# Order of TensorE work in a slot: value strips of two attentions put side by side

## The edit

Only TensorE's list changes, and only its order; no instruction is added or taken away. In each slot the first attention's values matmuls move from behind the projection piece to the slot's end, right ahead of the second attention's. Behind the four slots, the fifth projection piece (first half of the values' projection) moves from behind the last values groups to ahead of them.

```diff
@@ -735,8 +735,6 @@
                         adapter_transpose(a)
                     if pn is not None:
                         project(pn, g)
-                    if c1 is not None and g:
-                        values1(c1, g - 1)
                     if slot in up_in_slot:
                         up(up_in_slot[slot])
                     if slot in down_in_slot:
@@ -751,15 +749,17 @@
                         adapter_in(a)
                     if a is not None and g == 1:
                         adapter_out(a)
+                    if c1 is not None and g:
+                        values1(c1, g - 1)
                     if c2 is not None and g:
                         values2(c2, g - 1)
                     moe(step, g)
+                if pn is not None:
+                    project(pn, 4)
                 if c1 is not None:
                     values1(c1, NG - 1)
                 if c2 is not None:
                     values2(c2, NG - 1)
-                if pn is not None:
-                    project(pn, 4)
                 if a is not None:
                     y_transpose(a)
                 if c1 is not None:
```

## The program it belongs to

```python
x = x + attn1(cond(x, itype), Wq, Wk, Wv, Wo, bo)        # H = 16, DH = 64
y = adapter(x, ilang, W1, b1, W2, b2, gamma, beta)       # relu, residual, layernorm
u = y + attn2(layernorm(y, ln1_w), c_attn, c_proj)       # 16 heads of 8, causal
u = u + moe_mlp(layernorm(u, ln2_w), router_w, w1, w2)   # 8 experts, top 2, gelu
return x + u

# either attention, for each head h:
scores = q[h] @ k[h].T                # attn2: causal mask
p      = softmax(scores)              # over the keys
out[h] = p @ v[h]                     # the "values" matmuls
```

## The kernel as it stood

| | before |
|---|---|
| median of 3 runs | 376.84 us (376.31 to 377.21) |
| profiled execution, time / span | 376.26 us / 374.3 us |
| TensorE busy | 334.8 us (89%) |
| VectorE busy | 204.0 us (54%) |
| ScalarE busy | 195.6 us (52%) |
| GpSimd busy | 116.2 us (31%) |
| chain that ended last | PE 67%, DVE 16%, ACT 9%, issue 6%, DMA 1% |
| mean granted TensorE clock | 0.977 of full speed |

### Profiler output for the unedited kernel

How to read it: one execution, slowest core, us unless ns; L and a number is a source line. 1 busy time by engine, 2 the same in 40 slices (tenths; PEclk the granted TensorE clock), 3 DMA queues, 4 the chain that set the end, 5 groups by cost and what they waited for, 6 DMA issues and landing times.

```text
span 374.3 us, 7249 instructions
## 1 busy us (share of the span) xinstructions
PE 334.8 (89%) x2372; PEld 255.5 (68%) x2372; DVE 204.0 (54%) x604; ACT 195.6 (52%) x695; POOL 116.2 (31%) x171
## 2 busy tenths in 40 slices
PE   3999899999999889897998989987989877999986
PEld 2457867566887667685886867664677755788876
DVE  4602243625153956759377595868337673643653
ACT  1221123254654537287576875956565768683341
POOL 8000200012221244255536556464343522320100
PEclk9999999999999999999999999999598999899999
DMA  4995550510024014132131321304013130000000
GB/s 125 315 324 154 181 171 4 149 55 0 2 71 155 0 27 107 26 89 43 42 67 25 93 36 34 81 24 105 2 42 66 42 66 14 2 3 14 4 14 16
DMA packets 47657, 26.12 MB, mean 70 GB/s; under 512 B 22788, under 2 KB 44164, under 8 KB 47492
## 3 DMA queue, kind: packets, MB, share of 16 engines
q1 hardware_dynamic: 47188, 25.58, 25.0%
q10 hardware_dynamic: 432, 0.08, 0.1%
HBM read 21.97 MB, written 3.67 MB: 69 GB/s over the span
## 4 chain that ended last, share of the span: by engine, by line
PE 67%; DVE 16%; ACT 9%; issue 6%; DMA 1%; POOL 0%; ACTq 0%; DVEq 0%
PE bank L694 7%; PE bank L573 6%; PE bank L707 6%; PE bank L477 6%; PE bank L557 6%; PE bank L495 6%; PE bank L583 5%; PE bank L607 5%; PE bank L507 4%; PE bank L481 4%; DVE negmax L1037 3%; PE bank L560 3%; ACT prob L848 3%; DVE k L1053 2%; PE bank L598 2%
## 5 line engine op out<-in xcount | busy, mean ns | idle before, releaser
L1037 DVE TENSOR_REDUCE negmax<-bank 128x4 f32<-128x512 f32 x64 | 44.1, 690 | 46.5 <-PE bank L573 24.2
L402 POOL TENSOR_TENSOR prob<-prob,rinv 128x512 f32<-128x512 f32 x32 | 33.3, 1040 | 93.3 <-DVE rinv L1043 93.2
L848 ACT ACTIVATE prob<-bank,negmax 128x128 f32<-128x128 f32 x128 | 45.0, 364 | 25.5 <-DVE negmax L1037 25.5
L857 ACT ACTIVATE probT<-bank 128x512 f32<-128x512 f32 x64 | 37.7, 594 | 6.1 <-PE bank L583 5.9
L707 PE MATMUL bank<-hid_all,xTw 128*128 128x128 f32 x256 | 35.8, 287 | 1.0 <-ACT xTw L876 1.0
L573 PE MATMUL bank<-k,q 128*128 128x256 f32 x128 | 34.0, 388 | 2.9 <-ACT prob L848 2.8
L707 PEld LDWEIGHTS bank<-hid_all,xTw 128*128 128x128 f32 x256 | 33.0, 196 | 4.5 <-issue 2.2
L694 PE MATMUL bank<-sT,hid_all 128*128 128x256 f32 x128 | 33.6, 387 | 0.3 <-ACT xTw L876 0.3
L876 ACT ACTIVATE xTw<-bank 128x512 f32<-128x512 f32 x32 | 18.8, 597 | 27.3 <-PE bank L694 17.6
L973 DVE TENSOR_SCALAR hid_all<-bank 128x512 f32<-128x512 f32 x20 | 13.8, 691 | 33.9 <-PE bank L477 17.5
L1112 DVE SCALAR_TENSOR_TENSOR sT<-bank,wtok,sT 128x128 f32<-128x128 f32 x64 | 19.5, 345 | 23.5 <-PE bank L707 23.5
(11 more groups left out here) (149 smaller groups left out, 681.4 us busy)
## 6 DMA issues: line engine op xcount, KB each, us to landing
ew<-in_L_cond_expert_wi SPq DMA_DIRECT2D x8, 512.0 KB, 3.8
ew<-in_L_cond_expert_wo SPq DMA_DIRECT2D x8, 512.0 KB, 5.3
k_dram<-pieces SPq DMA_DIRECT2D x24, 96.0 KB, 1.7
ew<-q_dram SPq DMA_DIRECT2D x24, 96.0 KB
ew<-k_dram SPq DMA_DIRECT2D x24, 96.0 KB
hid_all<-in_L_ffn_w SPq DMA_DIRECT2D x1, 1024.0 KB, 4.9
sw<-in_L_cond_share_wi SPq DMA_DIRECT2D x3, 256.0 KB, 4.6
sw<-in_L_cond_share_wo SPq DMA_DIRECT2D x3, 256.0 KB, 5.5
```

The source lines that it names most:

```text
L402: g.tensor_tensor(part, part, rinv[t][b % 2][:, heads].unsqueeze(2).broadcast_to([P, HG, P]), ALU.mult).then_inc(norm_done[t], 1)
L848: last = a_(prob[t][b % 2][:, head, :], b_score[t][:, h * P:(h + 1) * P], ACT.Exp, bias=negmax[t][b % 2][:, head:head + 1], accum_out=rows ...
L857: a_(probT[t][m % 2][:, :, :], b_probT[t][:, :], ACT.Copy).then_inc(pT_done[t], 1)
L1037: v.tensor_reduce(negmax[t][b % 2][:, g * HG:(g + 1) * HG], b_score[t][:, :].rearrange("p (h k) -> p h k", h=HG), AX.X, ALU.max, negate=Tr ...
```

## Expected

TensorE was taken to set the pace in steps 5 to 8, VectorE for long stretches of steps 1 to 4. Terms 2.5 + 2.5 + 1.4 - 1.0 = 5.4 us, taken as 4.2 us, gave 372.6 us, range 368.0 to 377.0 us.

## On the chip

Run time went up by 1.1%.

| | before | after |
|---|---|---|
| median | 376.57 us (372.27 to 377.21, 4 runs) | 380.70 us (376.74 to 382.35, 4 runs) |
| ratio to before | | 1.011, 95% interval 1.0058 to 1.0161 |
| profiled execution, time / span | 376.26 / 374.3 us | 376.74 / 374.8 us |
| mean granted TensorE clock in it | 0.977 | 0.991 |

The change costs about 4 us. The two profiled executions lie only 0.5 us apart, because they did not have the same clock: the one of before holds a stretch at half speed that the one after does not, and the timed executions of after other than the profiled one (380.25, 381.15 and 382.35 us) had clocks of 0.986, 0.986 and 0.982. The traces have to be read by stretches at full clock.

What follows compares the result with a forecast made beforehand.

Steps and rivals of the forecast that it cites:

- Steps 1 to 4 I leave at zero: Steps 1 to 4, where VectorE sets the pace for long stretches: no gain or loss counted, 0 us.
- a gain of 4.2 us in steps 5 to 8: Steps 5 to 8, both attentions running: terms sum to 5.4 us, taken as 4.2 us for waits returning on ScalarE's exponentials.
- The price of the same move: Steps 5 and 6: output projection's wait for the second copy, no longer covered by the projection piece, loses 1.0 us in all.
- 17 changes from a narrow strip group to a full-width matmul: Steps 5 to 8, plus the adapter's matmul in seven steps: 17 exits saved at 0.15 us each, 2.5 us.
- the third values group's wait for the first output copy: Wait of 3.2 us for the first output half's copy: further transposes and scores hide about 2.5 us.
- the wait for the second attention's probabilities: Second attention's last group, wait of 2.1 us: the projection piece runs in that time in steps 5 and 6, gaining 1.4 us.
- up to 4 us more in its low end: Half speed behind the 1.64 us wait: a shorter wait may avoid the clock's fall, up to 4 us more gain.
- The rival told beside the forecast: All eight steps: later first-attention values stall VectorE's list, about 0.4 us a step, and the clock falls; 379.5 us, slower 0.13.

## Review

### Why the prediction was wrong

Forecast were 372.6 us and a faster kernel; measured were 380.7 us against 376.57, ratio 1.011 (1.0058 to 1.0161).

**The main cause.** The fifth projection piece of a step (first half of the values' projection), put ahead of the first attention's last values group, lengthened a chain that ran through VectorE. The piece must wait until VectorE has copied the keys out of the projection bank (TensorE waited 1.39 us for that in steps 2 and 3, 0.96 us before), and now the values group, its copy to `oT` and the output projection stand behind it. From the end of the key copies to the output projection it took 1.67 us before and 2.70 us after in step 3. The output projection came 0.85, 1.92 and 2.97 us later in steps 1, 2 and 3, and 4.35 us later in step 4. With the piece put back behind the first attention's last group and all else of the change kept, these steps took as long as before, and the kernel took 374.25 us, ratio 0.9958; with the piece moved alone it took 381.76 us, ratio 1.0129.

**The step that failed: "Steps 1 to 4 I leave at zero".** The prediction counted a gain of 4.2 us in steps 5 to 8, where TensorE sets the pace. It saw rightly that VectorE sets the pace in steps 1 to 4 for long stretches, and left them at zero, as if TensorE's order did not matter there. It does when an instruction that VectorE's list waits for is put behind one that waits for VectorE. Before, in steps 2 and 3, the piece ran beside VectorE's work, and nothing of TensorE stood between the key copies and the output projection. That term was a loss of 4.35 us, not 0: 2.97 us in steps 1 to 3 at full clock, and 1.38 us in step 4, of which about 1.0 us is the piece at half clock (2.08 us instead of 1.1). The price of the same move was seen, 0.5 us in each of steps 5 and 6, but only as a copy no longer covered; in steps 2 and 3 the whole piece (1.10 us) and the group (0.61 us) went into the chain. In steps 5 and 6 the wait for the copy was 0.27 us each.

**Steps 5 to 8: gains that were there and did not count.** The prediction took 2.5 us for 17 changes from a narrow strip group to a full-width matmul at 0.15 us each, 2.5 us for the third values group's wait for the first output copy, and 1.4 us for the wait for the second attention's probabilities, less 1.0 us for the second copy. The count of 17 is too high by four: it takes one change in each of seven steps for the adapter's narrow matmul joining a values group, but in steps 5 to 8 that matmul already stood right ahead of a narrow group of the second attention (in step 5 before, at 189.31 and 189.73 us), and three of the seven lie in steps 2 to 4, which were left at zero. Ten were saved in steps 5 to 8, 1.5 us.

The narrow groups side by side did save those changes of width: in the second slot of step 5, four transposes of the second attention, behind the projection piece instead of a values group, take 0.44 us instead of 0.59. The chain of waits after, step 5:

```profile
189.44 0.34 PE bank L621 x2
189.77 0.59 PE bank L583 x4
...
191.22 0.89 PE bank L557 x8
192.11 0.44 PE bank L583 x4
```

The first row of transposes (189.77) stands behind a narrow matmul of the adapter and still pays. The page "TensorEngine Tiling (Array Packing)" of the Trainium skill says, under "Key Properties", that a change of tiling mode drains TensorE. The trace agrees in so far as a change from narrow to full costs 0.15 us; a drain as such is not seen in it. But little of what was saved reached the end, and as little of the 2.5 and 1.4 us of hidden waits: with the values moved alone, steps 5 to 7 kept their length within 0.4 us, one way or the other. What limits them is again a loop through other engines. The same chain, later in that step (key copies and row maxima on VectorE, exponentials on ScalarE, then the scores):

```profile
195.80 0.81 PE bank L557 x8
...
196.78 0.68 DVE k L1053
...
197.48 0.69 DVE k L1053
...
199.97 0.70 DVE negmax L1037
...
200.97 1.25 ACT sw L848 x7
...
202.26 0.39 PE bank L641
```

From the end of the third projection piece of the step (192.42 us before, 196.61 after) to the last scores of the second attention it took 5.84 us before (198.26) and 5.65 us after (202.26). The values group had stood in that time, and moved out of it, it left a wait of 0.97 us in its place and came on top behind it: from those scores to the output projection it took 3.73 us before and 4.09 us after. So step 5 won 0.16 us ahead of the loop, 0.19 us in it, lost 0.36 us behind it, and came out even (23.64 and 23.65 us). The scores' waits for the exponentials went from 7.3 to 15.6 us in the kernel, and the kernel with the values moved alone, with 16.3 us of them, was faster than before (374.00 us, ratio 0.9935). The step that gained at full clock was step 8, 0.80 us: 19.35 us against 20.15 with the values in the old place, where the values' own wait of 1.64 us for the output copy is gone. (Step 6 won 0.15 us more with the values moved alone.) That is what there was of the 4.2 us forecast.

**The clock.** The prediction held up to 4 us more in its low end for the stretch at half speed behind that wait, 262 to 271 us in the trace before. With the wait gone the stretch is gone, in all four traces of kernels that move the values (two are of the change); but with the piece moved alone the wait of 1.64 us was still there and the step ran at full clock, so the link is not settled. It was worth about 2.4 us: 0.72 us in the length of step 8 and 1.7 us in the output projection behind it (3.72 against 2.02 us), by the comparison with a full-speed execution with the values in the same place. But other stretches fell: behind a wait of 1.86 us in step 4 the clock was 0.50 from 179 to 181 us, and so it fell behind the same wait (1.86 to 1.87 us) in each of the four traces that move the values; with the piece behind the first attention's last group this did not delay the output projection of step 4 (22.60 and 22.61 us, before 22.59). When the change was run again, three of four executions had a clock of 0.973 and took 382.79 to 385.40 us, where one at 0.995 took 378.29. Only the trace of the piece moved alone shows where such a loss can lie, behind the lengthened waits of steps 2 and 3; that it lay there in those three executions is argued, not shown.

**The rival told beside the forecast.** The prediction's way to a slower time gave 379.5 us, near the result. It had the right kind of mechanism (VectorE's list held up by an output copy that waits for later values), but it put the blame on the first attention's later values in all eight steps, about 0.4 us a step, and not on the projection piece. The values moved alone made the kernel faster, so the near number is luck.

### What to carry to other kernels

When one engine's order is changed where another sets the pace, ask of each pair that changes places: does the one now ahead wait for the pacing engine, and does the pacing engine wait for the one now behind? If both, the first goes into the chain, less what the pacing engine had to do meanwhile (here 1.10 us of the piece and 0.61 us of the group for a net 1.03 us in step 3), however small its share of the busy time. A wait that vanishes from one line may only have moved to the next: here the scores' waits doubled and the kernel with them was faster. So count what is won at a mark that comes once a step, not by lines of waits.

### What the runs showed of the hardware

The same wait does not always take TensorE's clock down. In steps 2 and 3 the same waits (1.39 us for the keys, then about half a microsecond for the copy) left the clock at 1.00 with the change run again, while with the piece moved alone it halved, from 2.4 to 1.2 GHz. The stretches 130 to 140 us and 140 to 145 us of that kernel, with the wait for the keys of step 2 in the first (length; busy us of TensorE, its weight loads, VectorE, ScalarE, GpSimd; granted clock; DMA share and GB/s):

```profile
130.00:140.00 10.00, 7.78 (x52) 5.39 (x53) 8.10 (x23) 4.21 (x19) 4.24 (x5) 0.92 0.09 21
140.00:145.00 5.00, 4.52 (x24) 3.92 (x21) 0.89 (x2) 0.60 (x1) 0.00 (x0) 0.50 0.03 8
```

And of the change run again, where step 2 runs 1.3 us earlier:

```profile
130.00:140.00 10.00, 7.15 (x55) 5.03 (x54) 7.80 (x20) 4.09 (x18) 4.24 (x5) 1.00 0.09 24
140.00:145.00 5.00, 5.00 (x36) 4.15 (x34) 1.86 (x6) 1.30 (x3) 2.39 (x5) 1.00 0.01 3
```

The wait of 1.64 us in step 8 was followed by half clock in the trace of before and not in that of the piece moved alone; the wait of 1.86 us in step 4 was followed by a stretch at half clock in all four traces that have it. Executions of one kernel, the change run again, spread over 7 us, from 378.29 us at a mean clock of 0.995 to 385.40 us at 0.973. The first profiled execution of the change, 376.74 us against 376.26 before, would by itself have told the change as neutral.
